# Exponentials and values of an attention kernel in two fp16 parts, with denominators summed on TensorE

## The chip, the cores and the metric

The kernel runs on the 8 cores of one Trainium2 chip. Each core takes 2 of the 16 batch elements and shares nothing with the others. The metric is device microseconds of the slowest core. PE is TensorE, ACT is ScalarE, DVE is VectorE, POOL is GpSimd and SP is the engine that issues the DMAs.

## What is computed

A gated block: cross attention of 256 queries on 1601 context rows with a relative position bias, then a mixture of 8 experts with 2 chosen.

```
x = x + tanh(g_xattn[0]) * attention(layernorm(x), ctx, Wq, Wk, Wv, Wo, rel_pos_bias, mask)
x = x + tanh(g_ffn[0]) * experts(layernorm(x), gate_w, w1, b1, w2, b2)

Q, K, V = rope(q @ Wq), rope(kv @ Wk), kv @ Wv          # 16 query heads, 4 key heads, 64 wide
scores  = Q @ K.T * 64 ** -0.5 + rel_pos_bias[|i - j|]   # masked
out     = softmax(scores) @ V @ Wo
```

All inputs are fp32. Matrix products that need fp32 accuracy are done either in fp32 or as three fp16 products of operands that are split in a high and a low part.

## The kernel before

The order of all work is written out by hand, engine by engine, with semaphores between the engines. Attention goes in 8 **units** (`u`): batch element `u // 4`, key head `u % 4`, with the 4 query heads that share it side by side, 1024 query columns. A unit has 13 **steps** (`t`), one for each tile of 128 context rows (the last has 65). What the trace shows as 128x1024 is one step's tile of transposed scores, context rows on the partitions.

In step `t` of unit `u` the engines do this:

- **PE** computes the scores of the next step, `scores(u, t + 1, ...)`: for each half of 512 columns a matmul with the high parts (L767) and one with the low parts (L772), into one of the two double banks `st0`, `st1`. It may begin when the exponential of the step two before has read the bank. In between stand the `chunk` matmuls (L743) for unit `u + 1`: 32 small score products, from which DVE takes the row maxima that unit `u + 1` subtracts. They go alternately to the banks `pa0` and `pa1`, two each in steps 0 to 3 and four each in steps 4 to 9. Then comes `times_v` (L790) of the step before: the values times the exponentials, in fp32, two matmuls of 64 output rows, one for each half of the columns, to the upper and the lower half of the bank `op`.
- **DVE** takes the maxima (L1049, L1052) and in steps 0 to 4 adds the bias to the scores in PSUM (L1074) before ACT may read them.
- **ACT** computes the exponential (L563) from PSUM to the fp32 ring `E` with 4 places.
- **POOL** adds each exponential tile to a running sum `esum` (L443). In the last unit DVE takes over some of these sums.
- Once in a unit PE forms the **denominators** from `esum` with a matrix of ones (L806, step 4 of the next unit), ACT takes their logarithm and the exponential of its negative (L578, L580), POOL multiplies (L468), PE applies Wo (`out_proj`, L817, step 11) and DVE adds to `X` (L1096). ACT copies the bank `op` out (`attention_out`, L569) in step 0 of the next unit.

The bank `mp` serves everything else of PE: the denominators, `out_proj`, the turned maxima, and the preparation of later units. `PREP` is a table of steps at which one round of rotated keys or queries is computed (`prep_round`: six fp16 matmuls, L696 to L698, which DVE then combines in three operations, L1022, L1023, L1031). `V_STEPS` is a table of steps at which two tiles of values of batch element 1 are computed (`values`: PE L696 to L698, then ACT copies to `V`, L545): steps 9, 10 and 12 of unit 2 and 0, 1, 2 and 12 of unit 3. `take(bank, semaphore, count)` makes PE wait until the last user of a bank has been read out.

ACT executes in order. The part of its program around the change is

```python
if t == 0 and u:
    attention_out(u - 1)
if t + 1 < KT:
    exp(u, t + 1)
...
if t == 4 and u:
    denominator(u - 1)
```

Ahead of the units stands a preparation (about 67 us), whose last part is the 32 chunks of unit 0, and behind them the experts (about 57 us): 16 jobs of `up` (L696 to L698), GELU (L616) and `down` (L880).

## Time and profile before

| what | value |
|---|---|
| median of 3 runs | 426.39 us (424.69 to 427.11) |
| profiled execution, its own time | 427.48 us |
| profiled execution, span of the slowest core (core 3) | 425.7 us |
| spans of all cores | 419.6 to 425.7 us |
| PE busy | 387.7 us (91%) |
| DVE busy | 277.1 us (65%) |
| ACT busy | 192.2 us (45%) |
| POOL busy | 279.0 us (66%) |

The profile page is of one execution on core 3. Busy time is the union of an engine's instructions; the ends of matmuls are modelled and overlap the next ones, so for PE the distance from one start to the next tells what a matmul costs, and the printed duration does not. A timeline row gives the start, the duration, the engine, the line, what is written and read, and in brackets the engine's idle time ahead of it with what ended it.

### The profile page before, as it was taken

To read this page: it belongs to the slowest core of one execution; us is meant where nothing else is said; L and a number is where in the kernel's file an instruction comes from. 1 tells how busy PE (TensorE), PEld (TensorE's weight loads), DVE (VectorE), ACT (ScalarE), POOL (GpSimd) and SP (SyncE) were. 2 spreads that over 40 slices of the span, in tenths; PEclk is the share of its full clock that TensorE was granted. 3 is DMA by queue.
4 is the path that set the end of the run, shared out by engine and by line. 5 is a ranking of instruction groups with operands and counts; after the bars stand their busy time and mean duration, and the time that the engine had idled before them with its cause. 6 is when DMAs were issued, how large, how long until landed. Compare 5 with 4: busy or idle time off the path is not lost.

```text
span 425.7 us, 5887 instructions; the slowest of 8 cores (419.6 to 425.7 us)
## 1 busy us (share of the span) xinstructions
PE 387.7 (91%) x2016; PEld 176.3 (41%) x2016; DVE 277.1 (65%) x701; ACT 192.2 (45%) x265; POOL 279.0 (66%) x142
## 2 busy tenths in 40 slices
PE   0755989999999999999999999999999979889997
PEld 0433343332334333443443333223223223479996
DVE  4772969886787868386869686774774807524322
ACT  4324104434724352454326343533644566597541
POOL 8284026988999798849787977997899886120000
PEclk9985559999999999999999999999999969999999
DMA  6899700344400360304003606403201010000000
GB/s 150 236 222 221 222 0 2 73 153 115 149 2 1 78 184 4 77 0 149 0 1 80 186 2 173 148 3 102 95 2 49 0 51 1 1 2 2 14 2 12
DMA packets 13685, 31.50 MB, mean 74 GB/s; under 512 B 2084, under 2 KB 3374, under 8 KB 13656
## 3 DMA queue, kind: packets, MB, share of 16 engines
q1 hardware_dynamic: 13656, 31.14, 26.7%
q8 instruction: 16, 0.26, 0.2%
q14 instruction: 13, 0.11, 0.1%
HBM read 22.72 MB, written 0.33 MB: 54 GB/s over the span
## 4 chain that ended last, share of the span: by engine, by line
PE 73%; DVE 12%; ACT 5%; DMA 4%; issue 3%; SPq 1%; POOL 1%; DVEq 0%; ACTq 0%
PE op L790 20%; PE pa L743 10%; PE st L767 10%; PE st L772 9%; PE pa L880 6%; PE mp L696 3%; DMA ident<-in_ident 2%; DVE st L1074 2%; DMA Q<-arena 2%; PE mp L806 2%; PE mp L697 2%; PE mp L698 2%; ACT E L563 2%; DVE junk L1049 2%; PE st L743 1%
## 5 line engine op out<-in xcount | busy, mean ns | idle before, releaser
L443 POOL TENSOR_TENSOR esum<-esum,E 128x1024 f32<-128x1024 f32 (+1 forms) x83 | 195.3, 2354 | 23.8 <-ACT E L563 16.6
L563 ACT ACTIVATE E<-st 128x1024 f32<-128x1024 f32 (+1 forms) x104 | 106.2, 1022 | 167.1 <-PE st L772 94.3
L790 PE MATMUL op<-E,V 128*64 128x512 f32 (+1 forms) x416 | 111.8, 621 | 0.0
L1052 DVE TENSOR_REDUCE pm<-pa 128x1 f32<-128x481 f32 x112 | 70.3, 652 | 17.8 <-PE pa L743 17.6
L767 PE MATMUL st<-Q,K 66*128 66x512 f16 (+1 forms) x208 | 78.5, 388 | 2.1 <-ACT E L563 2.1
L772 PE MATMUL st<-Q,K 128*128 128x512 f16 (+1 forms) x208 | 79.2, 387 | 0.0
L743 PE MATMUL pa<-K,Q 65*128 65x320 f16 x224 | 75.5, 338 | 0.6 <-issue 0.2
L1049 DVE CUSTOM_DVE_ANT_0 junk<-pa,WB 128x320 f32<-128x320 f32 x112 | 54.2, 489 | 17.6 <-PE pa L743 12.3
L1074 DVE SCALAR_TENSOR_TENSOR st<-WB,anyb,st 128x512 f32<-128x512 f32 (+1 forms) x48 | 48.0, 1016 | 15.2 <-PE st L767 14.3
L743 PEld LDWEIGHTS pa<-K,Q 65*128 65x128 f16 x224 | 21.7, 97 | 67.9 <-DVE pm L1049 37.3
L767 PEld LDWEIGHTS st<-Q,K 66*128 66x128 f16 (+1 forms) x208 | 21.0, 101 | 40.9 <-ACT E L563 24.6
L790 PEld LDWEIGHTS op<-E,V 128*64 128x64 f32 (+1 forms) x416 | 21.4, 136 | 32.5 <-issue 27.6
L426 POOL TENSOR_TENSOR arena<-arena 128x256 f32<-128x256 f32 (+1 forms) x14 | 9.9, 723 | 35.1 <-DVE arena L1017 35.1
L616 ACT ACTIVATE arena<-st,b_sb 128x256 f32<-128x256 f32 x64 | 25.0, 481 | 14.7 <-PE st L698 14.7
L438 POOL TENSOR_TENSOR esum<-E 128x1024 f32<-128x1024 f32 x8 | 18.9, 2362 | 18.5 <-ACT E L563 18.5
L880 PE MATMUL pa<-arena 128*128 128x128 f32 x256 | 30.9, 275 | 0.0
L772 PEld LDWEIGHTS st<-Q,K 128*128 128x128 f16 (+1 forms) x208 | 20.4, 101 | 24.8 <-issue 5.4
L880 PEld LDWEIGHTS pa<-arena 128*128 128x128 f32 x256 | 29.7, 192 | 0.2
L1216 DVE SCALAR_TENSOR_TENSOR X<-pa,wsel,X 128x128 f32<-128x128 f32 x32 | 9.7, 346 | 25.6 <-PE pa L880 25.6
L696 PE MATMUL mp<-arena 128*128 128x256 f16 (+2 forms) x56 | 15.5, 283 | 7.0 <-ACT V L545 4.1
L696 PE MATMUL st<-xnT,arena 128*128 128x256 f16 x64 | 17.5, 273 | 1.0 <-ACT arena L616 1.0
L450 POOL TENSOR_TENSOR arena<-arena 128x1024 f16<-128x1024 f32 (+1 forms) x8 | 13.8, 1728 | 5.8 <-ACT arena L533 5.8
(156 smaller groups left out, 465.3 us busy)
## 6 DMA issues: line engine op xcount, KB each, us to landing
WB<-bias_rel SPq DMA_DIRECT2D x8, 1536.0 KB, 7.9
K<-arena SPq DMA_DIRECT2D x24, 200.1 KB, 4.6
Q<-arena SPq DMA_DIRECT2D x24, 128.0 KB, 2.4
stage<-in_w SPq DMA_DIRECT2D x4, 512.0 KB, 3.7
arena<-in_w SPq DMA_DIRECT2D x4, 512.0 KB, 6.8
arena<-in_ctxT SPq DMA_DIRECT2D x2, 512.0 KB, 8.8
arena<-in_rope_k SPq DMA_DIRECT2D x2, 512.0 KB, 9.8
stage<-in_wq SPq DMA_DIRECT2D x2, 512.0 KB, 10.3
```

The costliest lines, as they stand in the source:

```text
L443: pool.tensor_tensor(acc[0:r], acc[0:r], E[0:r, n % ERING, :], ALU.add).then_inc(s["sum_up"], 1)
L563: act.activation(E[0:r, n % ERING, :], stp[n % 2][0:r, :], ACT.Exp).then_inc(s["e_up"], 1)
L616: act.activation(hid[n % HBUF][:, c * M:(c + 1) * M], stp[n % 2][:, c * M:(c + 1) * M], ACT.Gelu, bias=b1_sb[:, e * HC + c:e * HC + c + 1] ...
L696: pe.matmul(o, ah, bh, start=True, stop=False)
L743: pe.matmul(bank[bk][:, 0:n], Q1[0:MROW + 1, g, hq * 128:(hq + 1) * 128], K1[0:MROW + 1, g, k0:k0 + n], start=True, stop=True).then_inc(s[ ...
L767: last = pe.matmul(o, K1[0:XROW + 1, g, k], Q1[0:XROW + 1, g, cols], start=first, stop=not first)
L772: last = pe.matmul(o, K2[:, g, k], Q2[:, g, cols], start=first, stop=not first)
L790: last = pe.matmul(op[hf * D:hf * D + D, :], V[0:r, b, t, g * D:(g + 1) * D], E[0:r, n % ERING, hf * 512:hf * 512 + 512], start=(t == 0), ...
L880: last = pe.matmul(bank[bk][:, j * 128:(j + 1) * 128], hid[n % HBUF][:, t], W2[:, w], start=(c == 0), stop=(c == HC - 1))
L1049: dve.tensor_tensor_reduce(junk[:, i % 2, 0:n], src, WB[v % 2][:, j, a:a + n], 1.0, -3.0e38, ALU.add, ALU.max, pm[:, hq, c:c + 1]).then_in ...
L1052: dve.tensor_reduce(pm[:, hq, c:c + 1], src, AX.X, ALU.max).then_inc(s["pa_max"], 1)
L1074: dve.scalar_tensor_tensor(p3, WB[u % 2][:, j0:j0 + nj, t * 128:t * 128 + w], anyb[:, b:b + 1], p3, ALU.mult, ALU.add).then_inc(s["bias_do ...
```

## The change

The exponentials and the values are each kept as an fp16 high part and an fp16 low part.

- ACT evaluates each exponential twice from the same PSUM tile: `E` in fp32 and `EH` in fp16, now with a bias operand `lift` of ln(64).
- POOL no longer sums. It forms `EL = E - EH` in fp16 (`exp_low`).
- PE does ten fp16 matmuls of 64 output rows for a step instead of two fp32 ones: high values, low values and ones times `EH`, high values and ones times `EL`, each for both halves of the columns. The ones go to a bank `dn` of its own, so the denominators build up step by step; the separate `denominator` on PE and the sums on DVE are gone.
- `times_v` runs two steps behind (`LAG = 2`) instead of one. `attention_out` moves to step 1 and ACT's `denominator` from step 4 to step 1, right behind it. The multiplication on POOL moves from step 6 to step 4.
- The bank `mp` has become `dn`. What used `mp` inside the units now goes through `pa0` and `pa1` along with the chunks, each user taking the next of the two in PE's order (`ring_banks`).
- The values get a low part: ACT copies the high part, then DVE writes the low part (`values_low`), and only then is the bank free. On PE and DVE the rounds of `PREP` and `V_STEPS` stand ahead of a step's third chunk.
- The rings are `E` 3, `EH` 4 and `EL` 3 places.

```diff
-ERING = 4
+ERING, HRING, LRING = 3, 4, 3
+LAG = 2
...
-NORM_STEP = 6
+NORM_STEP = 4
...
+def ring_banks():
+    users = []
+    for u in range(UNITS):
+        for t in range(KT):
+            chunks = [("chunk", u + 1, i) for i in range(PA_FROM[t], PA_FROM[t + 1])] if u + 1 < UNITS else []
+            users += chunks[:2]
+            if u and t == OUT_STEP[u]:
+                users.append(("out", u - 1))
+            if (u, t) in PREP:
+                users.append(("prep", *PREP[u, t]))
+            if (u, t) in V_STEPS:
+                users.append(("values", V_STEPS[u, t]))
+            users += chunks[2:]
...
+    return {user: f"pa{i % 2}" for i, user in enumerate(users)}
...
+            def exp_low(u, t):
+
                 n, r = KT * u + t, rows(t)
-                acc = esum[:, u % 2, :]
...
+                pool.wait_ge(s["e_hi"], n + 1)
+                if n >= LRING:
+                    pool.wait_ge(s["pv_ps"], n - LRING + 1)
+                pool.tensor_tensor(EL[0:r, n % LRING, :], E[0:r, n % ERING, :], EH[0:r, n % HRING, :], ALU.subtract)\
+                    .then_inc(s["e_lo"], 1)
...
-                act.activation(E[0:r, n % ERING, :], stp[n % 2][0:r, :], ACT.Exp).then_inc(s["e_up"], 1)
+                act.activation(E[0:r, n % ERING, :], stp[n % 2][0:r, :], ACT.Exp, bias=lift[0:r, :])
+                act.activation(EH[0:r, n % HRING, :], stp[n % 2][0:r, :], ACT.Exp, bias=lift[0:r, :])\
+                   .then_inc(s["e_hi"], 1)
...
-                    if t == 0 and u:
+                    if t == LAG - 1 and u:
                         attention_out(u - 1)
+                        denominator(u - 1)
...
-                    if t == 4 and u:
-                        denominator(u - 1)
...
+                for hf in range(2):
+                    pe.matmul(op[hf * D:hf * D + D, :], vh, high[hf], start=first, stop=False)
+                for hf in range(2):
+                    pe.matmul(op[hf * D:hf * D + D, :], vl, high[hf], start=False, stop=False)
+                for hf in range(2):
+                    pe.matmul(dn[hf * D:hf * D + D, :], ones_h[0:r, :], high[hf], start=first, stop=False)
+                pe.wait_ge(s["e_lo"], n + 1)
+                for hf in range(2):
+                    pe.matmul(op[hf * D:hf * D + D, :], vh, low[hf], start=False, stop=final)
+                for hf in range(2):
+                    last = pe.matmul(dn[hf * D:hf * D + D, :], ones_h[0:r, :], low[hf], start=False, stop=final)
...
-                    if KT * u + t and t < KT - 1:
-                        times_v(*last_step(u, t))
+                    if KT * u + t >= LAG:
+                        times_v(*divmod(KT * u + t - LAG, KT))
...
+            def values_low(b, v, bk):
+                n, r = (2, 128) if 2 * v + 1 < KT else (1, rows(2 * v))
+                dve.wait_ge(s["v_hi"], VROUNDS * b + v + 1)
+                dve.tensor_tensor(V[0:r, b, 2 * v:2 * v + n, 1, :],
+                                  bank[bk][0:r, 0:n * HKV * D].rearrange("p (t c) -> p t c", t=n),
+                                  V[0:r, b, 2 * v:2 * v + n, 0, :], ALU.subtract).then_inc(s["v_sb"], 1)
```

The instructions move as follows. First PE at the start of unit 3, where values of `V_STEPS` fall. Before, this is PE's program from the round of values of step 0 to the scores and chunks of step 1 (`mp` is the bank of the values, `pa0` and `pa1` those of the chunks):

```order
L696 MATMUL mp<-arena 128x256 [waits v_sb]
...
L767 MATMUL st1<-Q1,K1 128x512 [waits e_up]
L743 MATMUL pa0<-K1,Q1 128x481 [waits pa_max]
L772 MATMUL st1<-Q2,K2 128x512
L767 MATMUL st1<-Q1,K1 128x512
L743 MATMUL pa1<-K1,Q1 128x480 [waits pa_max]
L772 MATMUL st1<-Q2,K2 128x512
L790 MATMUL op<-E,V 64x512 [waits v_sb,o_sb,e_up]
```

With the change, from the round of values of step 0 to the same scores and chunks:

```order
L712 MATMUL pa1<-arena 128x256 [waits pa_max]
...
L814 MATMUL op<-EH,V 64x512 x2
L816 MATMUL dn<-EH,ones_h 64x512 x2
...
L821 MATMUL dn<-EL,ones_h 64x512 x2
L784 MATMUL st1<-Q1,K1 128x512 [waits e_hi]
L759 MATMUL pa0<-K1,Q1 128x481 [waits pa_max]
L789 MATMUL st1<-Q2,K2 128x512
L784 MATMUL st1<-Q1,K1 128x512
L759 MATMUL pa1<-K1,Q1 128x480 [waits v_sb]
L789 MATMUL st1<-Q2,K2 128x512
```

The second chunk now waits for `v_sb`, which DVE gives when the low part of the values is written; before, no chunk waited for it. DVE's program at that place with the change, from the bias of step 1's tile on:

```order
L1091 SCALAR_TENSOR_TENSOR st0<-WB1,anyb,st0 128x1024 [waits st_ps]
L1046 TENSOR_TENSOR V<-pa1,V 128x2x256 [waits v_hi]
L1069 TENSOR_REDUCE pm<-pa0 128x1 [waits pa_ps]
L1069 TENSOR_REDUCE pm<-pa1 128x1 [waits pa_ps]
L1091 SCALAR_TENSOR_TENSOR st1<-WB1,anyb,st1 128x1024 [waits st_ps]
L1046 TENSOR_TENSOR V<-pa0,V 128x2x256 [waits v_hi]
```

The write of the low part (L1046) is new and stands between the bias of one step and the maxima of the next. Second, ACT at the start of unit 1. Before:

```order
L563 ACTIVATE E<-st 128x1024 [waits sum_up,pv_ps,bias_done]
L569 ACTIVATE oraw<-op 128x512 [waits pv_ps]
L563 ACTIVATE E<-st 128x1024 [waits sum_up,pv_ps,bias_done] x2
L518 ACTIVATE arena<-arena 128x1024 [waits v_ps,rope_ps,ctx0_in]
L563 ACTIVATE E<-st 128x1024 [waits sum_up,pv_ps,bias_done]
```

With the change:

```order
L578 ACTIVATE E<-st,lift 128x1024 [waits pv_ps,e_lo,bias_done]
L579 ACTIVATE EH<-st,lift 128x1024
L586 ACTIVATE oraw<-op 128x512 [waits pv_ps]
L594 ACTIVATE rden<-dn 128x512 [waits rq_up]
L596 ACTIVATE rden<-rden 128x512 [waits rden_up]
L578 ACTIVATE E<-st,lift 128x1024 [waits pv_ps,e_lo,bias_done]
L579 ACTIVATE EH<-st,lift 128x1024
L535 ACTIVATE arena<-arena 128x1024 [waits v_ps,rope_ps,ctx0_in]
```

The copy of `op` stands one step later, and both operations on the denominators now stand between it and the exponential of step 2.

## Rows read from the trace of the kernel before

**Rows 1.** The page, busy time of each engine

```profile
PE 387.7 (91%) x2016; PEld 176.3 (41%) x2016; DVE 277.1 (65%) x701; ACT 192.2 (45%) x265; POOL 279.0 (66%) x142
```

**Rows 2.** Stretches (unit 5; unit 7): length, busy PE, PEld, DVE, ACT, POOL; PE clock

```profile
264.00:299.00 35.00, 34.60 (x153) 10.98 (x153) 24.14 (x59) 15.37 (x17) 29.45 (x13) 1.00 0.27 89
332.00:368.00 36.00, 32.87 (x139) 10.79 (x138) 20.43 (x40) 19.75 (x30) 22.93 (x13) 0.91 0.05 15
```

**Rows 3.** Timeline of PE, steps 10 to 12 of unit 0, and one `down` of the experts

```profile
95.53 0.38 PE L767 MATMUL st<-Q,K 66*128 66x512 f16 x1
95.75 0.38 PE L772 MATMUL st<-Q,K 128*128 128x512 f16 x1
96.06 1.08 PE L790 MATMUL op<-E,V 128*64 128x512 f32 x4
97.07 0.27 PE L749 MATMUL mp<-ident,mred 128*8 128x128 f32 x1
...
98.14 1.94 PE L790 MATMUL op<-E,V 128*64 128x512 f32 x8
...
380.93 1.95 PE L880 MATMUL pa<-arena 128*128 128x128 f32 x16
```

**Rows 4.** Groups by line and form, all of the span (mean ns of one is the second number)

```profile
L443 POOL TENSOR_TENSOR esum<-esum,E 128x1024 f32<-128x1024 f32 x76 | 178.9, 2354 | 22.8 <-ACT E L563 16.6 <-POOL esum L438 0.5
L450 POOL TENSOR_TENSOR arena<-arena 128x1024 f16<-128x1024 f32 x4 | 8.7, 2176 | 0.0
L563 ACT ACTIVATE E<-st 128x1024 f32<-128x1024 f32 x96 | 98.1, 1023 | 160.5 <-PE st L772 87.7 <-DVE st L1074 70.3 <-POOL esum L443 1.8
L616 ACT ACTIVATE arena<-st,b_sb 128x256 f32<-128x256 f32 x64 | 25.0, 481 | 14.7 <-PE st L698 14.7
L589 ACT ACTIVATE arena<-mp 128x256 f32<-128x256 f32 x2 | 0.8, 409 | 0.0
L1017 DVE TENSOR_TENSOR arena<-pa,arena 128x512 f32<-128x512 f32 x9 | 6.0, 682 | 1.6 <-PE pa L698 1.6
L767 PEld LDWEIGHTS st<-Q,K 66*128 66x128 f16 x192 | 19.2, 100 | 39.2 <-ACT E L563 24.6 <-issue 6.3
```

**Rows 5.** Timeline, unit 3 step 5, chunks and round of keys

```profile
201.18 0.30 PE L743 MATMUL pa<-K,Q 65*128 65x320 f16 x1
201.69 0.49 DVE L1049 CUSTOM_DVE_ANT_0 junk<-pa,WB 128x320 f32<-128x320 f32 x1 [0.33 <-PE pa L743]
202.25 0.38 PE L743 MATMUL pa<-K,Q 65*128 65x481 f16 x1
202.69 0.42 DVE L1022 TENSOR_TENSOR arena<-mp,arena 128x256 f32<-128x256 f32 x1
203.82 1.21 DVE L1052 TENSOR_REDUCE pm<-pa 128x1 f32<-128x481 f32 x2
```

**Rows 6.** Timeline, start of unit 3: second chunks of steps 0 and 3, bias, copies

```profile
182.15 0.30 PE L743 MATMUL pa<-K,Q 65*128 65x320 f16 x1
...
188.44 0.59 ACT L545 ACTIVATE V<-mp 128x512 f32<-128x512 f32 x1
189.15 1.28 DVE L1074 SCALAR_TENSOR_TENSOR st<-WB,anyb,st 128x1024 f32<-128x1024 f32 x1
...
191.20 0.37 PE L743 MATMUL pa<-K,Q 65*128 65x480 f16 x1
195.10 0.60 ACT L578 ACTIVATE rden<-mp 128x512 f32<-128x512 f32 x1
```

**Rows 7.** Timeline: unit 6's last product, two exponentials in a row, GELU's first table

```profile
330.29 1.08 PE L790 MATMUL op<-E,V 65*64 65x512 f32 x4
...
340.78 1.94 ACT L563 ACTIVATE E<-st 128x1024 f32<-128x1024 f32 x2 [3.09 <-DVE st L1074]
...
368.90 1.28 ACT L616 ACT_TABLE_LOAD   x1
```

**Rows 8.** Timeline of DVE, its first chunk of unit 0

```profile
40.07 0.49 DVE L1049 CUSTOM_DVE_ANT_0 junk<-st,WB 128x320 f32<-128x320 f32 x1 [10.83 <-PE st L743]
```

More of the change, by code:

```diff
@@ L789, in times_v @@
+                low = [EL[0:r, n % LRING, hf * 512:hf * 512 + 512] for hf in range(2)]
+                first, final = t == 0, t == KT - 1
                 for hf in range(2):
[L790 to L808 removed]
@@ L816, in out_proj @@
                     for hh in range(2):
-                        last = pe.matmul(mp[:, q * 128:(q + 1) * 128],
+                        last = pe.matmul(bank[bk][:, q * 128:(q + 1) * 128],
                                          onorm[:, hh * M + q * 128:hh * M + (q + 1) * 128],
@@ L912, in _ @@
             for v in range(V_AHEAD):
-                values(0, v, ("mp", "op")[v % 2])
+                values(0, v, ("dn", "op")[v % 2])
             pe.wait_ge(s["init_pool"], 2)
```

241 lines of the change are left out of this document (107 added, 134 removed).

## Prediction

> **What bounds the kernel now.** I read the page first, then the busy time by stretch, then the timeline of PE. PE is busy 387.7 us, 91% of the span; POOL and DVE are at 66% and 65%, ACT at 45% [rows 1]. What the other engines do counts only where PE waits for it, and this change moves exactly those places.
>
> **PE's work in a step.** A full matmul of 512 columns starts 0.22 us after the one before it (95.53 to 95.75), while the values' four records hold PE for 1.01 us (96.06 to 97.07) [rows 3]. Two such groups in a row take 1.94 us where one takes 1.08 [rows 3], so a group costs 0.86 and going in and out of it 0.15. Sixteen fp32 records of 128 columns and full width take 1.95, 0.11 to 0.12 each [rows 3], so one of 512 columns takes 0.45 and four in a row 1.8. The group's 0.86 is half of that: its two halves run side by side, each in its 64 columns of the array. Ten fp16 matmuls in the same two halves are then five pairs of 0.22, 1.10, and with 0.10 to 0.15 for going in and out 1.20 to 1.25. I take +0.2 us a step. Units 0 to 6 have 91 steps: **+18.2**. In steps with a round of keys PE now has two banks for five users instead of three, and the cycle is: chunk 0 read by DVE, 0.56 (201.69 to the start of the next PE work at 202.25), round on PE and into DVE, 0.9 (six matmuls of half the columns, 0.11 each, and a delay), DVE's three operations, 1.13 (202.69 to 203.82), two maxima, 1.21 [rows 5]. That is 3.8, plus 0.1 for a late fourth chunk. Now DVE works from 201.69 to 205.03 and waits 0.33 for the next first chunk, 3.67: again +0.2, which the 91 steps already hold.
>
> **Denominators.** The fp32 group on PE goes, 1.01 like the values' and about 0.1 for going into it. In units 1 to 6 (those of 0 to 5): 6 x 1.1 = **-6.6**. POOL's operation falls from 2.35 to about 2.18, that of the same kind of operands [rows 4], but there are 104 instead of 91: 227 us instead of 214, and no more bound than now.
>
> **ACT at the start of a unit.** The exponential takes 1.02 us; a bias operand adds some 0.07 (0.481 with it against 0.409 without, both of 256 columns) [rows 4]. A pair takes 2.1 from start to end, and 2.0 when others follow at once, since two in a row take 1.94 [rows 7]. On average that hides: a unit is 35 us, ACT's load in it 13 x 2.0 and some 3 us. But in step 1 ACT waits for the last product of the unit before, copies `op`, does both operations on `dn`, and only then starts on the tile of step 2. From that product's end T: 0.1 + 0.6 + 0.6 + 0.65 [rows 6] and handoffs is T + 2.2, the pair ends at T + 4.3. PE has meanwhile done the scores of step 3 with two chunks (1.3) and the product of step 0 (1.3) and stands at T + 2.8, for the scores of step 4 need the bank that this pair reads. That is 1.5 of waiting, and 0.2 more as the pair of step 1, behind a bias of 1.28 [rows 6], ends a little after T. **6 x 1.7 = +10.2.** Today the copy alone (0.6) stands there, and the denominators come in step 4. Behind ACT's wait are queued the pair of step 2 and, in unit 1, the two copies of the context (+0.6).
>
> **Values of batch element 1.** This term is nearly as large as the first. A round of values now holds a bank of the chunks until ACT has copied the high part and DVE has written the low part. ACT's copy stands behind the exponentials of the next tile, which in steps 0 to 3 stand behind the bias. At the start of unit 3, from the moment PE may issue the held chunk: 0.4 to the end of the scores, 0.7 until DVE has done both maxima, bias 1.28, pair 2.1, copy 0.59 [rows 6], low part 0.68 (as L1017, the same read of PSUM and SBUF) [rows 4], handoffs 0.15: 5.9 us a round, as the next step's second chunk needs that bank. Three such rounds with ACT's 1.8 us of `op` and `dn` in one are 19.4; from the second chunk of step 0 to that of step 3 it takes 9.05 now (182.15 to 191.20) [rows 6]. Of the difference of 10.3, 2.3 are counted above (three products, and ACT at step 1): +8.0. The round of (2, 12) holds the first chunk pair of unit 3, +2.1; (2, 9) holds its own fourth chunk while ACT does a pair, a copy of the queries (1.06) and the values' copy, +2.5; (2, 10) holds `out_proj`, +0.7; (3, 12) as (2, 12), +1.8. Sum **+15.1**.
>
> **What is left.** Ahead of the units, seven low parts come to DVE. Four fall into the 10.83 us in which it waits for the first chunk [rows 8]; three stand between the maxima that bound that stretch: 3 x 0.68 = **+2.0**. The last product comes one step later behind the scores, so T of unit 0 is a step later: **+2.5**. In unit 0 rounds, bias and chunks share two banks in steps 1 to 3: +0.6, with the context's +0.6 **+1.2**. Unit 7: ACT does eleven pairs (22), `op` and `dn` (1.9), four pairs of weight conversions (1.2 each), small things of 1.5: T + 31. POOL, held up by its weight conversions behind ACT's, gives the last low part at T + 34.4, PE's product ends at T + 35.7, then copy, logarithm and exponential 1.9: the table for GELU is loaded at T + 37.6. Now: the last product of unit 6 ends at 330.29 + 1.01, the table is loaded at 368.90 [rows 7], also 37.6. **0**. The sums that leave DVE there save nothing, as ACT becomes that unit's bound. The experts don't change.
>
> Sum: 18.2 - 6.6 + 10.2 + 15.1 + 2.0 + 2.5 + 1.2 = **+42.6**. The profiled execution took 427.48 us (its span 425.7), 1.1 above the median of the three runs. 427.5 + 42.6 - 1.1 = **469.0 us**, 10% slower.
>
> **Unknown costs, from both sides.** No row shows 64-column fp16 pairs. Per step they cost at least 0 more (if the five pairs start without the loss of 0.15 of [rows 3], 1.08 against 1.01 and less waiting around it) and at most 0.3 (0.24 a pair): 0 to 27 us for 91 steps instead of 18. The chain of the values is worth at least 8 (if ACT is ahead when it begins) and at most 21. PE's waits there are 2 to 5 us long, and behind its wait in unit 7 the granted clock fell (mean 0.91 [rows 2]); at 1.2 GHz each affected step costs PE up to 1.5 us more, 0 to 6 us.
>
> A rule of the Trainium skill bears on the pair of exponentials. Its page ScalarE: Activation LUTs ("What ACT_TABLE_LOAD costs") puts an ACTIVATE with a per-partition bias at about 280 ns and 0.833 ns an element, back-to-back ones overlapping by about 93 ns. For 1024 columns that is an estimate of 1.13 us for one and 2.2 for a pair, where the rows give 2.1; with it the term of ACT would be 10.8 instead of 10.2 and the sum 43.2.
>
> **Rivals.**
> 1. *Faster* (5%). If ACT runs ahead of PE at the unit starts, as it does today where it waits 87.7 us for PE's scores [rows 4], its block at step 1 and the values' copies are hidden, and if the pairs cost PE nothing more than the fp32 group, then only the denominators' -6.6 and the start's +2.0 are left, with -4 of PE waiting less for exponentials now that it runs two steps behind: 427.5 - 8.6 - 1.1 = 418. It decides at T + 2.8: PE must find the pair of step 2 ended. Against it: ACT cannot run ahead of T, since its copy of `op` waits for that very product.
> 2. *The same within 0.5%* (3%): the pairs free and half of the waits; the mechanisms above would have to fail together.
> 3. *Loads of weights show* (4%). The ten matmuls load weights ten times. If a load cannot pass the matmul in flight in its own half of the array, each of five pairs costs a load of 0.10 more [rows 4]: 91 x 0.5 = 46, 516 us. Against it: in two fp32 groups in a row the second costs 0.86, which leaves no room for a load [rows 3]. The Trainium skill, TensorE: Matmul & The Clock Gate ("The mechanism"), states that a load overlaps matmuls in flight only if its rows differ; by that rule this is what would happen here, and the fp32 groups speak against it.
> 4. *The halves run one after the other* in fp16 (3%): five pairs of 0.43, +1.1 a step, some 575 us. The fp32 row speaks against it.
>
> **Chances.** The forecast's mechanisms, all slower: 85%, its own range 444 to 490, from the bounds: -18 and -7 below, +9, +6 and +6 above. That range leaves out the rivals and so holds about 8 in 10. Within 0.5% is about what a measurement of this kernel can tell from no change. Faster by more 5%, the same 3%, slower 92%.
>
> **What would show it.** After the change: a product of `times_v` from first start to the next full matmul 1.20 to 1.25 us; in step 3 of units 1 to 6 PE waiting about 1.5 us for ACT's `EH`; at the start of unit 3 steps of about 6 us, with PE's second chunk waiting for DVE's write of `V`; ACT near 300 us busy and POOL near 290. It is wrong if the product takes 1.0 or less, or 1.7 or more, if step 3 shows no wait for ACT, or if unit 3 is as long as unit 4 with the same rounds.

## The result and the profile after

The changed kernel takes **474.78 us** (median, 473.38 to 476.96) against 426.45 of the kernel before beside it: ratio 1.1144, 95% interval 1.110 to 1.119, or 11.4% slower. The forecast was 469.0 in a range of 444 to 490. Some executions of a kernel run with the cores of one die at a lower clock and last longer; all times and ratios here leave them out. The profiled execution took 476.96 us, its span 475.0 on core 7; the other cores' spans are 468.8 to 471.6.

The page of the changed kernel, busy time of each engine:

```profile
PE 409.8 (86%) x2604; PEld 198.6 (42%) x2604; DVE 291.8 (61%) x713; ACT 302.2 (64%) x369; POOL 284.6 (60%) x155
```

Against [rows 1]: PE has 22 us more to do, ACT 110, POOL 6. But the span grew by 49, so more than half of the growth is not work of PE. The stretches show where it lies.
```profile
154.50:209.40 54.90, 47.16 (x278) 19.71 (x277) 32.97 (x75) 33.16 (x36) 34.67 (x18) 0.91 0.24 66
209.40:261.90 52.50, 45.91 (x275) 18.59 (x274) 31.67 (x81) 30.45 (x33) 29.97 (x15) 0.90 0.14 43
...
304.60:342.30 37.70, 36.16 (x225) 14.25 (x224) 24.32 (x58) 28.96 (x30) 28.79 (x15) 1.00 0.28 99
...
379.10:415.10 36.00, 29.09 (x197) 12.35 (x196) 19.95 (x21) 30.66 (x40) 31.96 (x18) 1.00 0.05 16
```

Unit 5 is PE's (36.16 of 37.70). Units 2 and 3 are not: PE lies idle 7.7 and 6.6 us, and part of what it does, it does at a clock of 0.91 and 0.90. In unit 7 it lies idle 6.9 us.

**The product.** Timeline of PE, one product and what follows it, the same place as in [rows 3]:

```profile
102.10 0.41 PE L812 MATMUL op<-EH,V 128*64 128x512 f16 x2
102.34 0.38 PE L814 MATMUL op<-EH,V 128*64 128x512 f16 x2
102.34 0.11 PEld L816 LDWEIGHTS dn<-EH,ones_h 128*64 128x64 f16 x2
102.56 0.38 PE L816 MATMUL dn<-EH,ones_h 128*64 128x512 f16 x2
102.77 0.38 PE L819 MATMUL op<-EL,V 128*64 128x512 f16 x2
102.99 0.38 PE L821 MATMUL dn<-EL,ones_h 128*64 128x512 f16 x2
103.30 0.27 PE L766 MATMUL pa<-ident,mred 128*8 128x128 f32 x1
```

Each row is a pair, one matmul (PE) or one load of weights (PEld) in each half of the columns. Pairs start every 0.216 us, and the loads of the next pair run beside the matmuls of this one, as the row at 102.34 shows for L816. From 102.10 to 103.30 it is 1.20 us, where the fp32 group held PE 1.01.

**ACT's block.** Timeline, step 3 of unit 5 (the number in brackets is the idle time of the engine ahead of the row, and what ended it):

```profile
307.08 0.63 ACT L596 ACTIVATE rden<-rden 128x512 f32<-128x512 f32 x1
...
307.61 1.10 ACT L578 ACTIVATE E<-st,lift 128x1024 f32<-128x1024 f32 x1
...
308.61 1.11 ACT L579 ACTIVATE EH<-st,lift 128x1024 f16<-128x1024 f32 x1
...
309.77 0.39 PE L784 MATMUL st<-Q,K 66*128 66x512 f16 x1 [1.20 <-ACT EH L579]
```

ACT starts the pair of step 2's tile only when its logarithm and exponential of `dn` are done, and PE's next scores wait for the end of the second operation. This is the wait that the forecast put at 1.7.

**The values' chain.** Timeline, step 1 of unit 3:

```profile
203.83 1.11 ACT L578 ACTIVATE E<-st,lift 128x1024 f32<-128x1024 f32 x1 [3.04 <-DVE st L1091]
...
204.84 1.11 ACT L579 ACTIVATE EH<-st,lift 128x1024 f16<-128x1024 f32 x1
205.84 0.60 ACT L562 ACTIVATE V<-pa 128x512 f16<-128x512 f32 x1
...
206.47 0.69 DVE L1046 TENSOR_TENSOR V<-pa,V 128x512 f16<-128x512 f32 x1 [2.67 <-ACT V L562]
...
207.22 0.58 PE L759 MATMUL pa<-K,Q 65*128 65x480 f16 x1 [2.25 <-DVE V L1046]
...
207.59 0.63 PE L789 MATMUL st<-Q,K 128*128 128x512 f16 x1
...
208.41 1.28 DVE L1091 SCALAR_TENSOR_TENSOR st<-WB,anyb,st 128x1024 f32<-128x1024 f32 x1
```

Read from the bottom up: the next bias (208.41) stands on DVE behind the low part of `V`, that waits for ACT's copy, the copy stands behind two exponentials, and those wait for the bias of the step before. PE's second chunk wants the bank that the low part frees. The last PE row has another thing to see: a matmul of 512 columns takes 0.63 where it took 0.38. The granted clock has gone to its lower level, 1.2 GHz, at 206.7, inside this wait.

**Where the 49 us are.** From the traces of all eight cores before and after come the starts of the 104 products and the medians over the cores (us; those of units 2, 3 and 4 are the three units' medians added):

```
                        before   after   more   forecast
start to first product    64.1    72.0   +7.9      +4.5
unit 0                    35.3    37.3   +2.0      +3.2
unit 1                    39.7    42.9   +3.2      +3.8
units 2, 3, 4            119.3   147.8  +28.5     +24.7
units 5, 6                68.7    74.4   +5.7      +6.4
unit 7 and to the end     94.0    96.0   +2.0       0
```

The forecast's column is its own terms, sorted: 13 x 0.2 a unit, from unit 1 on -1.1 and +1.7 as well, 0.6 for unit 0 and for the context in unit 1, 15.1 for units 2 to 4.

The same products give the intervals on which the experiments are read. The interval of product (u, t) is its start less that of the one before; since products run two steps behind, (u, 1) stands in step 3 of unit u (before: in step 2).

### The profile page after: what moved, and what is told of

The parts are those of the page before. It is cut to its first block, busy times and chain, and to the rows that moved or that the text cites. A ratio compares the mean times of both kernels' runs of the same rounds, so it can differ in the third digit from the quotient of the medians.

```text
span 475.0 us, 7194 instructions; the slowest of 8 cores (468.8 to 475.0 us)
## 1 busy us (share of the span) xinstructions
PE 409.8 (86%) x2604; PEld 198.6 (42%) x2604; DVE 291.8 (61%) x713; ACT 302.2 (64%) x369; POOL 284.6 (60%) x155
## 4 chain that ended last, share of the span: by engine, by line
PE 57%; ACT 13%; DVE 10%; issue 6%; DMA 5%; POOL 4%; SPq 3%; DVEq 0%; ACTq 0%; POOLq 0%
PE pa L759 9%; PE st L784 7%; PE st L789 7%; PE pa L897 5%; PE op L812 4%; ACT EH L579 4%; POOL EL L459 4%; PE op L819 3%; PE dn L821 3%; DVE st L1091 3%; PE op L814 3%; PE dn L816 3%; ACT E L578 3%; DVE junk L1066 3%; PE pa L712 2%
## 5 line engine op out<-in xcount | busy, mean ns | idle before, releaser
L459 POOL TENSOR_TENSOR EL<-E,EH 128x1024 f16<-128x1024 f32 (+1 forms) x104 | 220.2, 2127 | 91.2 <-ACT EH L579 63.4
L578 ACT ACTIVATE E<-st,lift 128x1024 f32<-128x1024 f32 (+1 forms) x104 | 115.8, 1114 | 105.5 <-PE st L789 53.0
L579 ACT ACTIVATE EH<-st,lift 128x1024 f16<-128x1024 f32 (+1 forms) x104 | 115.5, 1111 | 0.0
L784 PE MATMUL st<-Q,K 66*128 66x512 f16 (+1 forms) x208 | 80.2, 393 | 15.7 <-ACT EH L579 13.1
L759 PE MATMUL pa<-K,Q 65*128 65x320 f16 x224 | 77.3, 345 | 13.7 <-DVE V L1046 12.8
L1069 DVE TENSOR_REDUCE pm<-pa 128x1 f32<-128x481 f32 x112 | 70.8, 652 | 22.2 <-PE pa L759 21.6
L759 PEld LDWEIGHTS pa<-K,Q 65*128 65x128 f16 x224 | 21.8, 97 | 70.7 <-DVE pm L1069 29.3
L812 PE MATMUL op<-EH,V 128*64 128x512 f16 (+1 forms) x208 | 42.9, 409 | 0.3 <-ACT rden L594 0.3
L819 PE MATMUL op<-EL,V 128*64 128x512 f16 (+1 forms) x208 | 40.5, 385 | 2.1 <-POOL EL L459 1.9
L816 PE MATMUL dn<-EH,ones_h 128*64 128x512 f16 (+1 forms) x208 | 40.6, 386 | 0.0
L814 PE MATMUL op<-EH,V 128*64 128x512 f16 (+1 forms) x208 | 40.6, 386 | 0.0
L821 PE MATMUL dn<-EL,ones_h 128*64 128x512 f16 (+1 forms) x208 | 40.3, 384 | 0.0
L633 ACT ACTIVATE arena<-st,b_sb 128x256 f32<-128x256 f32 x64 | 25.1, 482 | 14.7 <-PE st L714 14.6
L451 POOL TENSOR_TENSOR arena<-arena 128x256 f32<-128x256 f32 (+1 forms) x14 | 9.9, 724 | 36.2 <-DVE arena L1027 36.2
L712 PE MATMUL pa<-arena 128*128 128x256 f16 (+2 forms) x63 | 18.9, 307 | 12.4 <-DVE arena L1005 11.1
## 6 DMA issues: line engine op xcount, KB each, us to landing
arena<-in_rope_k SPq DMA_DIRECT2D x2, 512.0 KB, 10.2
```

The source lines that it names most:

```text
L459: pool.tensor_tensor(EL[0:r, n % LRING, :], E[0:r, n % ERING, :], EH[0:r, n % HRING, :], ALU.subtract)\
L578: act.activation(E[0:r, n % ERING, :], stp[n % 2][0:r, :], ACT.Exp, bias=lift[0:r, :])
L579: act.activation(EH[0:r, n % HRING, :], stp[n % 2][0:r, :], ACT.Exp, bias=lift[0:r, :])\
L759: pe.matmul(bank[bk][:, 0:n], Q1[0:MROW + 1, g, hq * 128:(hq + 1) * 128], K1[0:MROW + 1, g, k0:k0 + n], start=True, stop=True).then_inc(s[ ...
L784: last = pe.matmul(o, K1[0:XROW + 1, g, k], Q1[0:XROW + 1, g, cols], start=first, stop=not first)
L812: pe.matmul(op[hf * D:hf * D + D, :], vh, high[hf], start=first, stop=False)
```

## The experiments

Each is the changed kernel with the edit shown, unless it says otherwise. All ratios are to the kernel before; that of the change is 1.1144. 1% is 4.3 us. The time is that of the slowest of eight cores, so an effect that is the same on every core shows more plainly on the median core. Its span, averaged over the executions of each kernel (us):

```
change  e1     e2     e3     e4     e5     e6     e7     e8     e9     e10
470.5   455.0  466.5  461.7  457.0  466.6  463.2  460.1  444.4  436.0  451.9
```

### e1: the values' copy first

```diff
+   if (u, t) in V_STEPS:
+       values_out(1, V_STEPS[u, t], RING["values", V_STEPS[u, t]])
    exp(u, t + 1)
...
-   if (u, t) in V_STEPS:
-       values_out(1, V_STEPS[u, t], RING["values", V_STEPS[u, t]])
```

> The only edit: in the seven steps with a round of values, ACT copies the round's high part ahead of the next tile's pair of exponentials instead of behind it. Theory (the values' chain through the two shared banks is what units 2, 3 and 4 cost over the others, 22 us on the slowest core, because the copy stands 2.1 us of exponentials behind a bias): the copy now runs while DVE still does the bias, DVE's low part ends some 2.75 us after the scores instead of about 5.5, and the steps (3,0) to (3,2) fall from 9.5, 4.2, 3.5 us to about 3.5 each, those at the end of unit 2 likewise: 14 to 20 us less than the kernel of the change, some 457. Rival A (the bank is held by DVE's own order and by PE's ring of two, whoever copies first): within 3 us of no difference. Rival B (pulling the copy forward delays the exponentials by as much, and PE then waits for EH in place of V): 0 to 5 us less, with PE's waits for ACT EH grown.

459.38 us, ratio 1.0823 (1.079 to 1.086): about 14 us less. Timeline of ACT, DVE and PE in step 1 of unit 3:

```profile
194.34 1.28 DVE L1091 SCALAR_TENSOR_TENSOR st<-WB,anyb,st 128x1024 f32<-128x1024 f32 x1
...
194.83 0.60 ACT L562 ACTIVATE V<-pa 128x512 f16<-128x512 f32 x1 [0.62 <-PE pa L714]
...
195.53 0.68 DVE L1046 TENSOR_TENSOR V<-pa,V 128x512 f16<-128x512 f32 x1
...
195.66 1.11 ACT L578 ACTIVATE E<-st,lift 128x1024 f32<-128x1024 f32 x1 [0.24 <-DVE st L1091]
...
196.15 0.37 PE L759 MATMUL pa<-K,Q 65*128 65x481 f16 x1
...
202.35 0.45 PE L759 MATMUL pa<-K,Q 65*128 65x320 f16 x1 [2.16 <-DVE V L1046]
```

The copy runs beside the bias, and the low part follows the bias at once. The intervals that held rounds fall: (2,8) from 6.72 to 3.11, (2,11) 5.76 to 3.32, (3,0) 8.42 to 6.41, (3,1) 4.23 to 3.32. Units 2, 3 and 4 are 131.5 us together, 16.3 less than 147.8, and 91 of the 103 intervals agree within 0.06. In the trace of core 0 PE waits 12.0 us for DVE's write of `V` in the change, in six waits, and 2.2 in e1, in one; its 16 waits for `EH` add up to 11.5 in both. So the theory holds in kind and size, and both rivals fall. It missed in one step: (3,0) was to fall to 3.5 and stays at 6.41, for there ACT's block of step 1 stands ahead of the copy and one wait for `V` is left (202.35). And 1.7 of the 16.3 are not the copy's: they are a wait for a transfer at (4,10), told below.

### e2: the rounds of values moved to steps without chunks

```diff
-V_STEPS = {(2, 9): 0, (2, 10): 1, (2, 12): 2, (3, 0): 3, (3, 1): 4, (3, 2): 5, (3, 12): 6}
+V_STEPS = {(1, 10): 0, (1, 12): 1, (2, 10): 2, (2, 11): 3, (2, 12): 4, (3, 10): 5, (3, 12): 6}
```

> The only edit: the seven rounds of values are moved to steps without chunks, two in unit 1 (10, 12), three in unit 2 (10, 11, 12), two in unit 3 (10, 12), in place of (2,9), (2,10), (2,12), (3,0), (3,1), (3,2), (3,12). ACT's order within a step stays. Theory (a round costs only where a chunk of the next unit stands behind its bank): the start of unit 3 becomes like that of unit 2 or 5; what stays are the rounds of step 12, which hold the next unit's first chunks, and out_proj in unit 2: 12 to 18 us less than the kernel of the change, most of it out of unit 3. Rival A (a round costs about 3 us wherever it stands, since ACT and DVE are late by it): the time is only moved to units 1 to 3, difference within 3 us. Rival B (ACT's copies lengthen its block at the start of the unit in any case): 3 to 6 us less.

471.31 us, ratio 1.1094 (1.105 to 1.114): 2 us less than the change, which the intervals do not tell apart from nothing; the median core has 4.0 less. Unit 3 falls by 4.5 us, unit 2 by 5.3 and unit 4 by 1.7, but unit 1 grows by 6.2. The theory's 12 to 18 us are out, and rival A is the nearest: a round costs about 3 us in unit 1 too (6.2 for two). The reading of it, argued from the order and not shown by rows, is that in each step the copy still comes behind a pair of exponentials, and other users of the two banks (a round of keys, `out_proj`, the maxima, the next unit's first chunks) stand behind it in place of a chunk. With e1, it was less the place of the round that cost than the copy's place in ACT's order.

### e3: four pairs in place of five

```diff
-   for hf in range(2):
-       last = pe.matmul(dn[hf * D:hf * D + D, :], ones_h[0:r, :], low[hf], start=False, stop=final)
...
```

The denominators are then sums of the high part alone.

> Leaves out one of the five pairs of matmuls of a product, ones times the low part, so the denominators are sums of the high part alone. Theory (a pair of 64-column halves is 0.216 us and PE is the bound in units 0 to 6 except where it waits for ACT or in DVE's cycle of the rounds): 66 steps x 0.216 = 14 us less than the kernel of the change, at most 20 for 91 steps; the product takes 0.98 instead of 1.20 us. Rival A (ACT with two exponentials a tile bounds most steps): under 4 us less, PE idle grows by as much. Rival B (the cost is in going into and out of the half-width mode, not in the pairs): under 6 us less.

468.2 us, ratio 1.1007 (1.096 to 1.106): 6 us less, where the theory said 14, and 8.8 less on the median core. Of the 103 intervals some 45 fall by 0.216, 9.6 us together. The rest is told by two things. Those with a round of keys stay at 3.87, to 0.01. And some grow: (3,12) by 0.76, (4,0) by 0.67, (6,10) by 0.59, (7,12) by 0.88. The mean granted clock of the cores was 0.920 to 0.951, that of the change 0.938 to 0.957, and the cores' spans lie 13 us apart (455.1 to 467.9). The kernel's time is that of the slowest. Core 2, with 455.1, did get its 14 us (469.0 in the change).

### e4: the fp32 exponential over 128 columns

It leaves out seven eighths of `E`; POOL reads the 128 columns eight times (not in the cut below).

```diff
-   act.activation(E[0:r, n % ERING, :], stp[n % 2][0:r, :], ACT.Exp, bias=lift[0:r, :])
+   act.activation(E[0:r, n % ERING, 0:128], stp[n % 2][0:r, 0:128], ACT.Exp, bias=lift[0:r, :])
```

> Leaves out work of the first exponential: the fp32 one covers 128 of its 1024 columns, and POOL reads those 128 eight times over, so that its operation keeps its length; the fp16 one stays whole. ACT's pair falls from 2.1 to about 1.4 us (the first pass 0.3 to 0.35). Theory (ACT costs time only in its block at step 1 of a unit, in the values' chain, ahead of unit 0 and in unit 7): 6 x 0.75 + 6 x 0.75 for the rounds that PE waits for + 5 of unit 7 + 1 = 15 us less, 10 to 20. Rival A (the second evaluation is hidden everywhere, PE is the bound): within 3 us of none. Rival B (ACT's load bounds every unit): 91 x 0.7 = 60 us less, at least 30, down to the time before the change.

462.53 us, ratio 1.087 (1.083 to 1.091): 11.6 us less, within the theory's 10 to 20. The interval (u, 1) falls from 3.86 to 3.11 in units 1, 2, 4, 5 and 6, and unit 7 with what follows by 1.7. The largest part is the values': units 2 to 4 take 139.5 instead of 147.8. ACT costs time where PE waits behind its blocks; its busy time falls from 302 to 226 us, and that buys 12.

### e5: the high part as a copy of the fp32 one

```diff
-   act.activation(EH[0:r, n % HRING, :], stp[n % 2][0:r, :], ACT.Exp, bias=lift[0:r, :])
+   act.wait_ge(s["e_f"], n + 1)
+   act.activation(EH[0:r, n % HRING, :], E[0:r, n % ERING, :], ACT.Copy)
...
-   pe.wait_ge(s["e_hi"], n - 1)
+   pe.wait_ge(s["e_f"], n - 1)
```

`e_f` is a new semaphore that the fp32 exponential gives (left out of the cut).

> The fp16 part is a copy of the fp32 exponential in SBUF instead of a second exponential from PSUM, and PE's scores wait only for the fp32 one, so a bank of scores is free after 1.1 instead of 2.1 us; ACT does as much as before. Theory (in step 3 of a unit PE waits because the scores of step 4 need the bank that the pair of step 2 still reads): the interval of products there falls from 3.86 to about 2.8, six units x 1.05 = 6 us less, and 1 to 2 more in unit 7 and ahead of unit 0; the values' chain in units 2 to 4 keeps its length. 5 to 9 us less than the kernel of the change. Rival A (PE waits for EH itself, not for the bank, since the product needs it): within 2 us of none. Rival B (the wait between the two operations and the copy make the pair longer): 2 to 5 us more.

472.68 us, ratio 1.1135 (1.108 to 1.119). The step did what was said, five times over: (u, 1) goes from 3.86 to 2.85 in units 1, 2, 4, 5 and 6. Timeline of core 5, step 3 of unit 5:

```profile
301.34 1.06 ACT L580 ACTIVATE EH<-E 128x1024 f16<-128x1024 f32 x1
...
301.37 0.39 PE L785 MATMUL st<-Q,K 66*128 66x512 f16 x1 [0.20 <-ACT E L578]
```

PE's scores start as the copy of `EH` starts, not as it ends. The median core is 3.9 us shorter over all executions (6 in the two profiled ones, 464.6 against 470.7), but the timed ratio gives back 0.4, at most 3 by its interval. Some of the gain is lost again within the cores: (1,2), where the context's copies stand behind the pair, grew by 1.1, (2,12) by 1.2 and (3,0) by 1.2. The rest is lost between them: the slowest core was 3 to 7 us behind the median one, in the change 2 to 4. So the theory is shown in its step, five times 1.0; of its 5 to 9 us for the kernel a core gets 4 and the time nothing that can be told from noise.

### e6: no sums at all, and e7: their bank for the rounds

e6 leaves out both pairs of ones and so the denominators. ACT's two operations on them keep their place and length (0.62 and 0.63 us) as copies of another tile, and PE's first product of a unit now waits for the second of them, 0.5 us a unit on core 0, which it did not in the change. e7 leaves out the same and gives the bank `dn` to the rounds of keys and queries.

```diff
-   for hf in range(2):
-       pe.matmul(dn[hf * D:hf * D + D, :], ones_h[0:r, :], high[hf], start=first, stop=False)
...
-   for hf in range(2):
-       last = pe.matmul(dn[hf * D:hf * D + D, :], ones_h[0:r, :], low[hf], start=False, stop=final)
```

and for e7, in `ring_banks`, also

```diff
-   if (u, t) in PREP:
-       users.append(("prep", *PREP[u, t]))
...
+   ring.update({("prep", *qr): "dn" for qr in PREP.values()})
```

> Leaves out both pairs of ones and with them the denominators: ACT's two operations on them keep their place and size but read an SBUF tile; the dn bank lies idle from unit 0 on. The step with a round of keys or queries is 3.87 us in the kernel of the change and was 3.87 still with four pairs. Theory (such steps are bound by the cycle of two banks through DVE, the others by PE): the 23 steps with a round stay at 3.87, the others fall by 0.43 each, so some 50 x 0.43 + 1 = 22 us less than the kernel of the change, 16 us less if the clock of PE falls more often with the waits. Rival (PE's half-width products bound every step): 91 x 0.43 = 39 us less.

> As e6, and the rounds of keys and queries inside the units use the idle dn bank in place of a turn in the ring of two, as the kernel before had a bank for them. Theory (what made these steps 3.87 instead of 3.67 is the lost bank, not the product): they fall to 3.5 to 3.67, where DVE's four maxima and three operations are the bound, so 23 x 0.3 = 7 us less than e6, and the steps of units 5 and 6 do not change. Rival A (DVE's chain alone is the cycle, whatever the bank): as e6 within 1.5 us. Rival B (a round in a bank of its own lets DVE fall behind at the chunks): steps of 3.87 again, and longer ones after them.

e6 takes 471.73 us, ratio 1.1102 (1.106 to 1.115): two pairs less in 104 products, 45 us of starts (2 x 0.216 x 104), and the kernel gains 2; the median core gains 7.3. The theory's 16 to 22 are not reached on either count. The steps of a round stay at 3.87, as the theory has it. In units 5 and 6 the steps with four chunks go from 3.05 to 2.61, 0.43 less, so those were PE's. What ate it stands in the stretches of e6 for units 3, 4, 5 and 7:

```profile
203.00:254.60 51.60, 41.74 (x225) 15.69 (x224) 31.93 (x81) 31.59 (x34) 29.93 (x15) 0.86 0.15 47
254.60:300.30 45.70, 41.49 (x196) 14.34 (x195) 28.78 (x70) 29.09 (x31) 30.70 (x15) 0.81 0.30 85
300.30:336.60 36.30, 33.72 (x174) 11.87 (x174) 24.39 (x58) 28.84 (x30) 28.03 (x14) 0.91 0.28 102
...
369.70:408.80 39.10, 28.53 (x145) 10.38 (x144) 23.38 (x21) 30.58 (x39) 32.89 (x18) 0.86 0.04 14
```

In the change the clock of units 4, 5 and 7 was 1.00 and that of unit 3 0.90. Here it is 0.81, 0.91 and 0.86, and 0.86, and PE is busy for 41.49 us in unit 4 where it was busy for 39.46 with more to do. Timeline of e6, start of unit 7:

```profile
368.99 4.87 DVE L1118 TENSOR_SCALAR std<-mv 128x2 f32<-128x2 f32 x1
...
369.60 4.22 POOL L459 TENSOR_TENSOR EL<-E,EH 128x1024 f16<-128x1024 f32 x2
...
371.39 0.38 PE L789 MATMUL st<-Q,K 128*128 128x512 f16 x1
...
377.25 0.49 PE L784 MATMUL st<-Q,K 66*128 66x512 f16 x1 [3.81 <-ACT EH L579]
...
377.54 0.63 PE L789 MATMUL st<-Q,K 128*128 128x512 f16 x1
...
377.96 0.63 PE L784 MATMUL st<-Q,K 66*128 66x512 f16 x1
```

Behind a wait of 3.81 matmuls start 0.43 apart instead of 0.22, the lower of the two levels. With less work on PE the waits are longer, and behind them its work costs twice. This wait has a cause of its own, though. DVE owes the bias of the next tile, and ahead of it stands a small operation of the second layer norm, on 128x2 elements, that lasts 4.87 us. The same one lasts 0.17 us in the kernel before and 1.48 in the change, and on every core of the change and of e6 it ends 0.03 us after an operation of POOL (here the second of the row at 369.60). In e6 three low parts of POOL follow each other there without a pause, in the change one ends alone. So the 2.9 us by which the interval (7,1) grew, from 3.45 to 6.39, come from DVE and POOL; the granted clock falls only at 377.4, behind them. Why POOL has no pause there in e6 stays open. The mean clock of the cores was 0.894 to 0.929, and in all four executions the slowest core stood 4 to 8 us behind the median one.

e7 took 464.06 and 465.95 us, two executions and so too few for an interval; that is some 6.7 less than e6, and 3.0 less on the median core. Steps with a round: 3.72 instead of 3.87, in nearly all. Timeline of the change, unit 3:

```profile
237.62 0.27 PE L714 MATMUL pa<-arena 128*128 128x256 f16 x1
...
238.33 0.42 DVE L1032 TENSOR_TENSOR arena<-pa,arena 128x256 f32<-128x256 f32 x1 [0.42 <-PE pa L714]
```

and of e7:

```profile
233.18 0.42 DVE L1028 TENSOR_TENSOR arena<-dn,arena 128x256 f32<-128x256 f32 x1 [0.27 <-PE dn L714]
...
233.52 0.42 DVE L1029 TENSOR_TENSOR dn<-dn,arena 128x256 f32<-128x256 f32 x1
```

With a bank of its own the round is ready sooner, and DVE idles 0.27 ahead of it, not 0.42. The difference of 0.15 is the whole of the step's. So the theory holds in kind, at half its size: 3 us of the median core by this, not 7. The rest lies between the slowest cores.

### e8: untangled, and e9: with four pairs

e8 is e1 and e5 together, with `attention_out` given to DVE and the second operation on `dn` behind the exponentials of step 3. It leaves nothing out. In the diff `denominator(u - 1, 0)` is the logarithm alone and `denominator(u - 1, 1)` the operation behind it; the copy stands in DVE's step 1 behind the bias. e9 is e8 with the edit of e3.

```diff
-   attention_out(u - 1)
-   denominator(u - 1)
+   act.wait_ge(s["pv_ps"], KT * u)
+   denominator(u - 1, 0)
...
+   if t == 2 and u:
+       denominator(u - 1, 1)
...
+   dve.wait_ge(s["pv_ps"], KT * (u + 1))
...
+   dve.tensor_copy(oraw[:, :], op[:, :]).then_inc(s["o_sb"], 1)
```

> The whole computation, with four edits to ACT's program at once: the values' copy ahead of the exponentials (as e1), the fp16 part copied from SBUF (as e5), the copy of op given to DVE, and the second operation on the denominators moved behind the exponentials of step 3. ACT's block at step 1 is then one logarithm. Theory (what the change costs beyond its products is made of ACT's block, 6 x 1.4 at step 3 of the units, the values' chain, 16, and ACT's load in unit 7 and ahead of unit 0, 4 to 6): 28 to 32 us less than the kernel of the change, some 445. The rest over the kernel before is products, 0.2 in some 80 steps, and the lag. Rival A (the blocks hide one another, and with one gone the next shows: PE waits for POOL's low part, 2.13 us a tile, or for DVE): 18 to 22 less. Rival B (it beats the kernel before, so the products cost nothing): 48 less.

> e8 with the pair of ones times the low part left out, as e3 is to the kernel of the change. The pair is worth 0.216 us in every step that PE bounds. Theory (in e3 only 8 of the expected 14 us came out, because the steps at a unit's start waited for ACT and the clock fell more often): with ACT's block gone the pair also counts at a unit's start, 13 us less than e8, some 436, as long as the clock stays; steps with a round stay at 3.87. Rival A (POOL's low part, 2.13 us a tile, or ACT's pair of 2.0 is now the bound of light steps): 6 us less or under. Rival B (less work on PE makes more waits and a lower clock, as in e6, where two pairs less gave 2 us): within 3 us of e8, with more of the stretches at 1.2 GHz than in e8.

e8 takes 449.3 us, ratio 1.0577 (1.053 to 1.063): 24 us less than the change (26 on the median core), between the 28 to 32 of the theory and the 18 to 22 of rival A. e9 takes 441.44, ratio 1.035 (1.029 to 1.041): 8 less than e8 by the times and the median core, 10 by the ratios, not 13. Stretches of e8, units 2, 3, 5 and 7:

```profile
150.50:194.00 43.50, 42.98 (x280) 18.55 (x281) 32.51 (x76) 33.06 (x35) 32.75 (x18) 1.00 0.33 84
194.00:237.20 43.20, 42.10 (x277) 17.82 (x278) 33.17 (x82) 30.72 (x32) 30.41 (x15) 1.00 0.14 39
...
279.80:315.70 35.90, 35.90 (x226) 14.22 (x225) 24.57 (x59) 28.85 (x29) 28.11 (x14) 1.00 0.28 90
...
350.80:388.60 37.80, 30.92 (x197) 12.69 (x196) 22.38 (x27) 30.90 (x39) 32.38 (x18) 0.96 0.05 15
```

PE is full again in units 2, 3 and 5. What fell short is unit 7 and the start, which were to gain 4 to 6: the start gained 1.8, and unit 7 lost 1.8, with (7,12) at 6.29 instead of 4.72. A wait for a transfer at (4,10), told below, also stays (3.55). ACT's order is not that unit's bound alone, for POOL is busy for 32.38 of 37.80. Timelines of PE at (7,12), of the change and of e8:

```profile
413.15 0.41 PE L819 MATMUL op<-EL,V 128*64 128x512 f16 x2 [1.94 <-POOL EL L459]
```

```profile
385.38 0.41 PE L822 MATMUL op<-EL,V 128*64 128x512 f16 x2 [2.09 <-POOL EL L459]
```

In both PE waits there for POOL's low part, and ACT had written the high part 2.4 us before POOL, busy with other work, began on it; so POOL holds (7,12). The 1.6 more in e8 come behind the wait: the twelve matmuls of 256 columns that follow start 0.21 apart, those of the change 0.11. The waits for `V` are down to 1.0 us. In e9, some 57 intervals fall by 0.216 (12.3 us together), 33 stay, and ten grow, (2,10) by 0.96, (7,9) by 0.51, (1,2) by 0.45: the theory in kind, again less what the waits take. More intervals fall than in e3, but the median core gains much the same (8.4 us, 8.8 in e3).

### e10: products one step behind

```diff
-LAG = 2
+LAG = 1
```

On top of e8.

> e8 with the product one step behind the scores, as in the kernel before, in place of two. Theory (the second step of lag costs one step, about 3 us, once, and is needed because exponential, copy and low part take 1.1 + 1.0 + 2.1 us one after the other, and more behind a bias): PE waits for EL in nearly every step without a round, 0.3 to 1.5 us each, so 20 to 50 us more than e8, and units 5 and 6 fall to 41 us or more. Rival (PE's step is longer than the chain of one tile, so the lag only costs): 3 us less than e8.

456.94 us, ratio 1.0737 (1.071 to 1.077): 7 us more than e8, not 20 to 50, and not 3 less. The theory had the wait right and its place and size wrong. On core 0 PE waits 12.6 us for `EL` in 20 waits, 7.7 of them in unit 7, where e8 waits 3.3. Steps with four chunks are still 3.05; the steps behind a bias, three of unit 6 and unit 7 are longer, and the first product comes 4.1 us earlier. Timeline of core 0 of e10, unit 5:

```profile
284.11 1.10 ACT L578 ACTIVATE E<-st,lift 128x1024 f32<-128x1024 f32 x1
...
285.24 1.06 ACT L580 ACTIVATE EH<-E 128x1024 f16<-128x1024 f32 x1
...
286.37 2.13 POOL L459 TENSOR_TENSOR EL<-E,EH 128x1024 f16<-128x1024 f32 x1 [0.48 <-ACT EH L580]
...
289.59 0.38 PE L822 MATMUL op<-EL,V 128*64 128x512 f16 x2
```

From the first exponential's start to the low part's end it is 4.39 us, and the product of that tile wants its low part at 289.59, 1.1 later than 288.50. The expectation added up the chain and set it against one step, but a product stands at the end of its step, and its low part behind three pairs.

## Why the prediction came out as it did

**The bound and the mechanisms: right in the main.** PE's products, ACT's block at step 1 and the values' chain are most of what the kernel lost, and e1, e4, e5 and e8 take the last two away piece by piece. The sum came within 6 us partly because errors of both signs met in it, as the terms below show.

**Product: right in size.** 1.20 us, the low end of 1.20 to 1.25, so +0.19 a step. By the rule of the Trainium skill that the forecast weighed (TensorE: Matmul & The Clock Gate, "The mechanism"), loads into the same rows would not run beside matmuls in flight and would have shown between the pairs; the rows at 102.34 and 102.56 are 0.216 apart with two loads beside the matmuls, so the trace does not agree with it here. That rules out the third and the fourth rival, whose totals were also added up a little high: 469 with 46 more is 515, not 516, and with 91 times 1.1 more it is 569, not 575.

**Steps with a round: right.** The forecast had 3.9 by its cycle, or 3.67 and 0.2 more, and 3.87 was measured. The cycle was the right reason: e3 and e6 leave it at 3.87 with one and two pairs less. Of the 0.20 over before, 0.15 is the lost bank (e7).

**Denominators: right.** Units 5 and 6 together are 5.7 longer: +5.2 for 26 products, -2.2 for two fp32 groups and +2.8 for two blocks (below) make 5.8; the forecast had 6.4.

**ACT's block: a little less than forecast.** 1.2 of waiting at step 3 (307.08 and on) and 3.86 instead of 2.26 for the interval, 0.2 of which is the product. That is 1.4, not 1.7, eight or nine of the 10.2; in e8, without the block, the interval is 2.59, 1.3 less. The pair itself was as forecast: each lasts 1.10 to 1.11 and the second starts 1.00 after the first.

**Values: the largest miss, by two things beside the chain.** The forecast had +15.1 on top of the regular 3.2 a unit. Units 2 to 4 grew by 28.5 on the median core, 18.9 over that, and 21 on core 7. Two things are in the gap. One is the clock: at 206.7 us it falls to 1.2 GHz on core 7, inside the wait of 2.25, and its units 2 and 3 have 0.91 and 0.90. The cores spent 10 to 21 us of units 2 to 4 at the lower level; the three with the least of it took 146.3 to 146.8 us for them, core 7, with the most, 150.1. The forecast had this in its range (0 to 6) and not in its sum. The other is a wait it had not seen at all, at the end of unit 4. Timeline, SP's queue and PE:

```profile
292.70 1.09 SPq L322 DMA_DIRECT2D Q<-arena  x2
...
293.83 1.21 SPq L324 DMA_DIRECT2D Q<-arena  x2
...
295.09 0.69 SPq L334 DMA_DIRECT2D Q<-mT  x1
...
299.07 0.39 PE L784 MATMUL st<-Q,K 66*128 66x512 f16 x1 [1.84 <-DMA Q<-mT]
```

The maxima of unit 5 stand on SP's queue behind the queries of the last pair, and PE needs them for its first scores. The interval (4,10) is 3.88 instead of the 2.17 that it is in e1. This is +1.7, and it is not the order of the queue: counted from product (4,9), the queue issues at the same times in e1. The DMA packets tell more. The maxima go in eight packets of 256 bytes. In e1, e2 and e5 all eight start within 0.2 us, some 1.1 us after (4,9), on every core. In the change and in e8 seven do, and the eighth starts 1.0 to 1.8 later, after the end of a packet of 16 KB of instructions (0.9 to 1.5 us long) that e1 has near there too. That the late packet stood behind the instructions on one DMA engine is inferred from these times; the trace does not name the engine. So this 1.7 is no price of the values: of the 16.3 that e1 gives back, 14.6 belong to the chain and to the clock behind it, next to the forecast's 15.1 for the chain alone. The same 1.7 is in what units 2 to 4 gain in e2, e4 and e5.

Within the term the parts were off both ways. The first four steps of unit 3 grew by 10.9, that is 8.4 beyond the products and ACT's block, where the forecast had 8.0 and 2.1; the rest of units 2 to 4 has 10.5 where it had 5.0.

**The start: sized too small, +4.5 for +7.9.** e10 and e8 part it: with lag one the first product is 2.0 us later than before (forecast for the low parts: 2.0), and the second step of lag costs 4.1 (forecast 2.5, the length of one step; there the step has a bias and two exponentials in it, 3.4 to 3.6). The other 1.8, from e8 to the change, is mostly scatter: e1, e2, e3 and e6 do the same as the change up to the first product and have it at 70.8, 71.6, 70.7 and 72.0 us, the change at 72.0 and e8 at 70.2.

**Unit 0 and the end.** Unit 0 took 2.0 for 3.2, unit 7 with the experts 2.0 for 0. The chain of ten terms behind this zero was near: it put the table of GELU at T + 37.6, and on core 7 it is loaded at 418.19, 37.9 after the last product of unit 6. What it was set against was off. The 37.6 of the kernel before was read on core 3, whose granted clock was 0.91 in that unit; the median core had 36.2. The bound was named wrongly too: PE waits at (7,12) for POOL and not for ACT (413.15), although the forecast's own chain had POOL's last low part as its last link.

The forecast was too small by 3.8 (units 2 to 4), 3.4 (start, up to 1.3 of it scatter) and 2.0 (end), and too large by 2.5 (units 0, 1, 5 and 6): 6.7 us on the median core, 5.8 in the time.

## What to carry to other kernels

An operation that frees a shared bank belongs ahead of the bulk work of its engine: one line in ACT's order (e1) was worth 14 us here, moving the work to quieter places 2 at most (e2). When PE works beside engines that it waits for, price a cut or an addition of PE work by the steps that PE bounds, and read the granted clock before and after: here 45 us of matmuls less gave 7 on the median core and 2 in the time (e6); steps that DVE bounds, waits and the lower clock took the rest. For a program on eight cores compare the cores' median as well as the slowest; what falls on cores unevenly goes into the time by its maximum. And set a forecast against the median core of the kernel before, not against a stretch in which its slowest core had a low clock.
